# Query and key parts sent straight from SBUF to interleaved slots, without the DRAM copy, and a new instruction order

### Which function is being tuned?

```python
def attn(x, w_attn, w_proj):              # self-attention, causal
    qkv = x @ w_attn                       # 256 query columns, 16 key, 16 value
    att = einsum('bhqd,bkd->bhqk', q, k) / sqrt(16)
    att = softmax(where(causal, att, -inf))
    return (att @ v) @ w_proj
def xattn(x, ctx, Wq, Wkv, Wproj, q_gamma, k_gamma):
    q, k, v = heads(x @ Wq), heads(ctx @ Wkv)
    q, k = rmsnorm(q, q_gamma), rmsnorm(k, k_gamma)   # over the 16 dims of a head
    return (softmax(einsum('bhld,bhmd->bhlm', q, k) / 4) @ v) @ Wproj
def ffn(x, weights, scale, bias):
    return clip((x @ sign(weights).T) * scale + bias, -100, 100)
x = layernorm(x + attn(x)); x = layernorm(x + xattn(x, ctx)); x = layernorm(x + ffn(x))
```

### What does the change do?

- The DRAM copy goes. Each 16-partition slot is written by one SBUF-to-SBUF transfer of 128 KB straight from a part. The part's 128 partitions, two halves and 256 tokens are read in order, and the slot takes every sixth of the 96 partitions instead of 16 neighbouring ones. A slot is sent as soon as its part (high, mid or low) is there; before, all three parts were awaited together.
- The buffers of parts are doubled (alternating by `b`).
- To make that order right, the heads are reordered in the weights on the host (`halves`), the norm's views of queries and keys follow, and the mask column `kdrop` is built from `slot_of`. One gamma column now serves both halves, so the scaled copy and the subtraction of a key's high part are one instruction each, where they were two.
- Two memsets (`kaX`'s last rows, `vaX`) move from VectorE to GpSimd, and TensorE waits for constants only at the step that needs them.
- `ORDER` is new for every engine; SyncE's and TensorE's lists are shown.

```diff
-Q_RUNS = ((0, 0, 3), (3, 0, 2), (5, 0, 1))
-K_RUNS = ((0, 0, 1), (1, 0, 1), (2, 0, 2), (4, 1, 2))
-K_PART1, K_PART2 = 3 * HD, 5 * HD
+
+Q_SLOTS = ((0, 3, 5), (1, 4), (2,))
+K_SLOTS = ((0, 1, 2), (3, 4), (5,))
+K_PART1, K_PART2 = 3, 5
...
     "SP": """
-loadR@4 mX@6 loadX qSspill@2 weights:0@3 kXspill@5 qXspill@5 kXstack@5 qXstack@5 mS@3 store@8 loadC@3 qSstack@2
-weights:1@3
+loadR@4 kXstack:0@5 kXstack:1@5 qXstack:0@5 kXstack:2@5 qXstack:1@5 qXstack:2@5 mS@3 store@8 weights:1@3 loadC@3
+qSstack:0@2 qSstack:1@2 qSstack:2@2 weights:0@2 mX@5 loadX
 """,
     "PE": """
-maxS:7@2 maxS:8@2 x2T@6 qkX:13@5 qkX:14@5 qkX:15@5 maxS:9@2 maxS:10@2 t3S@3 maxS:11@2 ffn@6 qS pvX:1@5 mS@2 kv:0@3
-t1X:0@5 t1X:1@5 kv:1@3 maxX:0@4 qkS:0@2 maxX:1@4 t2X@5 maxX:2@4 maxX:3@4 qkS:1@2 qkS:2@2 maxX:4@4 maxX:5@4 t3X@5
-maxX:6@4 qkS:3@2 maxX:7@4 qkS:4@2 qkS:5@2 qkS:6@2 qkS:7@2 maxX:8@4 qkS:8@2 x1T@3 qkS:9@2 maxX:9@4 qkS:10@2 maxX:10@4
-maxX:11@4 maxX:12@4 qkS:11@2 maxX:13@4 q@3 maxX:14@4 maxX:15@4 pvS:0@2 vT@1 mX@4 kX@3 pvS:1@2 kvS maxS:0@1 maxS:1@1
-maxS:2@1 qkX:0@4 qkX:1@4 qkX:2@4 maxS:3@1 t1S:0@2 qkX:3@4 qkX:4@4 t1S:1@2 qkX:5@4 maxS:4@1 qkX:6@4 qkX:7@4 maxS:5@1
-qkX:8@4 qX@3 qkX:9@4 qkX:10@4 pvX:0@4 qkX:11@4 maxS:6@1 t2S@2 qkX:12@4
+qkX:11@5 qkX:12@5 maxS:8@2 x2T@6 qkX:13@5 maxS:9@2 qkX:14@5 qkX:15@5 pvX:0@5 qX@4 maxS:10@2 ffn@6 maxS:11@2 t3S@3 mS@2
+pvX:1@5 kv:0@3 qS t1X:0@5 kv:1@3 maxX:0@4 maxX:1@4 qkS:0@2 qkS:1@2 t1X:1@5 maxX:2@4 qkS:2@2 qkS:3@2 maxX:3@4 qkS:4@2
+t2X@5 maxX:4@4 maxX:5@4 qkS:5@2 qkS:6@2 maxX:6@4 t3X@5 qkS:7@2 qkS:8@2 maxX:7@4 qkS:9@2 maxX:8@4 maxX:9@4 maxX:10@4
+qkS:10@2 qkS:11@2 maxX:11@4 pvS:0@2 maxX:12@4 x1T@3 maxX:13@4 maxX:14@4 maxX:15@4 q@3 mX@4 kvS vT@1 kX@3 pvS:1@2
+maxS:0@1 maxS:1@1 qkX:0@4 qkX:1@4 qkX:2@4 maxS:2@1 t1S:0@2 maxS:3@1 qkX:3@4 qkX:4@4 qkX:5@4 maxS:4@1 t1S:1@2 qkX:6@4
+maxS:5@1 qkX:7@4 maxS:6@1 qkX:8@4 qkX:9@4 maxS:7@1 qkX:10@4 t2S@2
 """,
...
-    "qS_spilled": 16, "kX_spilled": 16, "qX_spilled": 16,
-    "qS_stacked": 16 * len(Q_RUNS), "qX_stacked": 16 * len(Q_RUNS), "kX_stacked": 16 * len(K_RUNS),
+    "qS_stacked": 16 * SLOTS, "qX_stacked": 16 * SLOTS, "kX_stacked": 16 * SLOTS,
...
-        qg = sb("qg", [P, DC])
-        kg = sb("kg", [P, DC])
-        gamma = sb("gamma", [P, DC])
+        qg = sb("qg", [P, 1])
+        kg = sb("kg", [P, 1])
+        gamma = sb("gamma", [P, 1])
         kdrop = sb("kdrop", [QK_ROWS, 2])
+        slot_of = sb("slot_of", [QK_ROWS, 2, HD])
...
-        partS = sb("partS", [P, PARTS, DC, T], BF16)
+        partS = [sb(f"partS{j}", [P, PARTS, DC, T], BF16) for j in range(2)]
...
-        kvraw = sb("kvraw", [P, TT, 2 * D])
+        kvraw = sb("kvraw", [P, 2, TT, D])
...
-        partX = {n: sb(n + "_parts", [P, PARTS, DC, T], BF16) for n in "kq"}
+        partX = {n: [sb(f"{n}_parts{j}", [P, PARTS, DC, T], BF16) for j in range(2)] for n in "kq"}
...
-            def spilling(tag, parts):
-                def emit(b, k):
-                    sp.wait_ge(signal[tag + "_low"], done(b, tag + "_low"))
-                    if b >= 1:
-                        sp.wait_ge(signal[tag + "_stacked"], done(b - 1, tag + "_stacked"))
-                    sp.dma_start(spill[tag].rearrange("a c p t -> p (a c) t"),
-                                 parts[:, :, :, :].rearrange("p a c t -> p (a c) t"))\
-                        .then_inc(signal[tag + "_spilled"], 16)
-                return emit
-
-            def stacking(tag, runs, dst, scores):
-                def emit(b, k):
+            def stacking(tag, parts, slots, dst, scores):
+
+                def emit(b, part):
                     if b >= 1:
                         sp.wait_ge(signal[scores], done(b - 1, scores))
-                    sp.wait_ge(signal[tag + "_spilled"], done(b, tag + "_spilled"))
-                    src = spill[tag].rearrange("a c (e h) t -> (a c e) h t", h=H)
-                    for slot, part, n in runs:
-                        sp.dma_start(dst[slot * HD:(slot + n) * HD, :, :], src[part * HD:(part + n) * HD, :, :])\
+                    ready = tag + ("_high", "_mid", "_low")[part]
+                    sp.wait_ge(signal[ready], done(b, ready))
+                    for slot in slots[part]:
+                        sp.dma_start(dst[slot:QK_ROWS:SLOTS, :, :],
+                                     parts[b % 2][:, part, :, :].rearrange("p c t -> p (c t)"))\
                             .then_inc(signal[tag + "_stacked"], 16)
                 return emit
...
-            pe.wait_ge(const_set, 7)
-            pe.wait_ge(ones_set, 6)
...
-                if b >= 1:
-                    act.wait_ge(signal["kX_spilled"], done(b - 1, "kX_spilled"))
-                else:
+                if b >= 2:
+                    act.wait_ge(signal["kX_stacked"], done(b - 2, "kX_stacked"))
+                if b == 0:
                     act.wait_ge(gamma_set, 1)
-                for c in range(DC):
-                    act.activation(partX["k"][:, 0, c, :], w[:, c * T:(c + 1) * T], ACT.Copy, scale=gamma[:, c:c + 1])\
-                        .then_inc(signal["kX_high"], 1)
+                act.activation(partX["k"][b % 2][:, 0, :, :], w[:, :].rearrange("p (c t) -> p c t", c=DC), ACT.Copy,
+                               scale=gamma[:, :]).then_inc(signal["kX_high"], 1)
 
...
-            dve.memset(kaX[QK_ROWS:ROWS, :, :].rearrange("p h t -> p (h t)"), 1.0).then_inc(ones_set, 1)
-            dve.memset(vaX[:, :, :, :].rearrange("p t h d -> p (t h d)"), 1.0).then_inc(ones_set, 1)
-            dve.wait_ge(const_set, 9)
+            dve.wait_ge(const_set, 11)
+            dve.tensor_reduce(kdrop[:, :], slot_of[:, :, :], AX.X, ALU.add).then_inc(ones_set, 1)
+            dve.wait_ge(ones_set, 5)
 
...
-                    dve.tensor_reduce(ss[n][:, :], squares[n][:, :, :].rearrange("p t (h d) -> p (t h) d", d=HD), AX.X,
+                    dve.tensor_reduce(ss[n][:, :].rearrange("p (a h) -> p a h", h=HC), squares[n][:, :, :].rearrange("p t (c d h) -> p (t c) h d", c=DC, d=HD), AX.X,
                                       ALU.add).then_inc(signal[n + "_ss"], 1)
...
-                    dve.tensor_tensor(normed[n][:, :, :].rearrange("p t (d h) -> p t h d", d=HD),
-                                      src.rearrange("p t (h d) -> p t h d", d=HD),
-                                      rs[n][:, :].rearrange("p (t h) -> p t h", t=TT).unsqueeze(3)
-                                      .to_broadcast([P, TT, H, HD]), ALU.mult).then_inc(signal[n + "_norm"], 1)
+
+                    dve.tensor_tensor(normed[n][:, :, :].rearrange("p t (c d h) -> p (t c) d h", c=DC, d=HD),
+                                      src.rearrange("p t (c d h) -> p (t c) d h", c=DC, d=HD),
+                                      rs[n][:, :].rearrange("p (a h) -> p a h", h=HC).unsqueeze(2)
+                                      .to_broadcast([P, TT * DC, HD, HC]), ALU.mult).then_inc(signal[n + "_norm"], 1)
...
-                for c in range(DC):
-                    sent = signal["kX_rest"] if c < DC - 1 else w.drained
-                    dve.scalar_tensor_tensor(restX["k"][:, c, :], w[:, c * T:(c + 1) * T], gamma[:, c:c + 1],
-                                             partX["k"][:, 0, c, :], ALU.mult, ALU.subtract).then_inc(sent, 1)
+                dve.scalar_tensor_tensor(restX["k"][:, :, :], w[:, :].rearrange("p (c t) -> p c t", c=DC), gamma[:, :],
+                                         partX["k"][b % 2][:, 0, :, :], ALU.mult, ALU.subtract).then_inc(w.drained, 1)
 
...
+            pool.wait_ge(const_set, 11)
+            pool.memset(kaX[QK_ROWS:ROWS, :, :].rearrange("p h t -> p (h t)"), 1.0).then_inc(const_set, 1)
+            pool.wait_ge(const_set, 12)
+            pool.memset(vaX[:, :, :, :].rearrange("p t h d -> p (t h d)"), 1.0).then_inc(const_set, 1)
+            pool.wait_ge(const_set, 13)
 
...
+    wkv = a["L0_xattn_Wkv"]
+
+    def halves(w):
+
+        return w.reshape(D, HC, DC, HD).transpose(0, 2, 3, 1).reshape(D, D)
+
     laid = {
         "xT": x.transpose(0, 2, 1).reshape(B * D, T),
         "x": x.reshape(B * T, D),
         "ctxT": ctx.transpose(0, 2, 1).reshape(B * D, T),
-        "w_q": w_attn[:, :D].reshape(D, H, HD).transpose(0, 2, 1).reshape(D, D),
-        "w_kv": np.concatenate([w_k] * SLOTS + [w_v] * 2, axis=1),
-        "w_proj": a["L0_attn_w_proj"], "wq": a["L0_xattn_Wq"], "wkv": a["L0_xattn_Wkv"],
+        "w_q": halves(w_attn[:, :D]),
+        "w_kv": np.concatenate([np.repeat(w_k, SLOTS, axis=1), w_v, w_v], axis=1),
+        "w_proj": a["L0_attn_w_proj"], "wq": halves(a["L0_xattn_Wq"]),
+        "wkv": np.concatenate([halves(wkv[:, :D]), wkv[:, D:]], axis=1),
         "wproj": a["L0_xattn_Wproj"], "q_gamma": a["L0_xattn_q_gamma"], "k_gamma": a["L0_xattn_k_gamma"],
         "ffn_wT": a["L0_ffn_weights"].T, "ffn_scale": a["L0_ffn_scale"], "ffn_bias": a["L0_ffn_bias"],
...
```

More of the change, by code:

```diff
@@ L50 @@
 """,
     "ACT": """
[L52 to L55, removed]
```

(89 more changed lines are left out.)

7 lines of the change are left out of this document (3 added, 4 removed).

### What did one profiled run look like?

One profiled execution on the slowest core, in us unless ns is written; L12 is line 12 of the kernel. 1 busy time (PEld: TensorE's weight loads), 2 busy tenths in 40 slices (PEclk: granted clock), 3 DMA queues, 4 the chain that ended last, 5 costly groups with the idle time before them and its releaser, 6 DMA issues. The chain is left out here.

```text
span 765.9 us, 15792 instructions
## 1 busy us (share of the span) xinstructions
PE 683.5 (89%) x5488; PEld 462.5 (60%) x5504; DVE 580.9 (76%) x1193; ACT 426.5 (56%) x865; POOL 340.7 (44%) x301
## 2 busy tenths in 40 slices
PE   4598789999999999999999999999999998967683
PEld 3354557576766766676757676676666665543342
DVE  4544687788989797979888897979797978574623
ACT  2135267675747575756667584747575756534040
POOL 1026463644537281827264553728182827352001
PEclk9679899999999999999999999999999999998675
DMA  4353545453555546463634354453646351606000
GB/s 143 84 132 63 135 91 136 87 123 75 129 111 112 133 91 140 101 129 84 145 84 126 84 133 105 112 133 78 142 88 139 71 130 39 131 8 134 7 14 27
DMA packets 68095, 77.18 MB, mean 101 GB/s; under 512 B 8113, under 2 KB 63153, under 8 KB 63409
## 3 DMA queue, kind: packets, MB, share of 16 engines
q1 hardware_dynamic: 68016, 76.18, 44.2%
HBM read 52.56 MB, written 23.07 MB: 99 GB/s over the span
## 5 line engine op out<-in xcount | busy, mean ns | idle before, releaser
L848 DVE TENSOR_REDUCE peakX<-work 128x2 f32<-128x512 f32 x256 | 161.1, 681 | 15.1 <-PE work L444 13.8
L712 ACT ACTIVATE ptX<-score 128x512 f32<-128x512 f32 x256 | 135.3, 615 | 10.0 <-PE score L481 9.9
L704 ACT ACTIVATE ptS<-score 128x512 f32<-128x512 f32 x192 | 100.3, 606 | 21.4 <-PE score L467 20.8
L1059 POOL TENSOR_SCALAR_AFFINE_SELECT ptS<-ptS 128x512 f32<-128x512 f32 (+1 forms) x96 | 83.6, 906 | 35.6 <-ACT ptS L704 35.6
L1090 POOL TENSOR_SCALAR ve<-mv 128x2 f32<-128x2 f32 x48 | 11.5, 241 | 192.2 <-DVE mv L944 192.1
L444 PE MATMUL work<-kaX,qaX 96*128 96x256 bf16 x512 | 86.0, 276 | 9.7 <-DMA qaX<-spill_qX 7.2
L834 DVE TENSOR_REDUCE peakS<-work 128x2 f32<-128x512 f32 x128 | 82.5, 683 | 16.0 <-PE work L425 14.6
L481 PE MATMUL score<-qaX,kaX 98*128 98x256 bf16 x512 | 84.7, 285 | 9.6 <-DMA qaX<-negX 8.3
L1072 POOL TENSOR_TENSOR q_rsq<-q_msq,halfpow 128x32 f32<-128x32 f32 x16 | 90.8, 5674 | 2.6 <-POOL q_msq L1067 0.4
L1072 POOL TENSOR_TENSOR k_rsq<-k_msq,halfpow 128x32 f32<-128x32 f32 x16 | 87.0, 5435 | 2.3
L444 PEld LDWEIGHTS work<-kaX,qaX 96*128 96x128 bf16 x512 | 48.4, 99 | 44.9 <-DMA qaX<-spill_qX 11.1
(11 more groups left out here) (117 smaller groups left out, 1328.4 us busy)
## 6 DMA issues: line engine op xcount, KB each, us to landing
kaX<-spill_kX SPq DMA_DIRECT2D x32, 256.0 KB, 4.7
spill_qS<-partS SPq DMA_DIRECT2D x16, 384.0 KB, 3.7
qaS<-spill_qS SPq DMA_DIRECT2D x16, 384.0 KB, 4.6
spill_kX<-k_parts SPq DMA_DIRECT2D x16, 384.0 KB, 2.7
spill_qX<-q_parts SPq DMA_DIRECT2D x16, 384.0 KB, 2.7
qaX<-spill_qX SPq DMA_DIRECT2D x16, 384.0 KB, 7.1
xT<-in_xT SPq DMA_DIRECT2D x16, 256.0 KB, 3.0
ctxT<-in_ctxT SPq DMA_DIRECT2D x16, 256.0 KB, 2.7
```

Source lines behind the costliest of these rows:

```text
L704: act.activation(dst.rearrange("p h q -> p (h q)"), score_of(b, "S", c)[:, :], ACT.Exp, scale=SCALE)\
L712: act.activation(ptX[:, kt, h:h + 2, :].rearrange("p h q -> p (h q)"), score_of(b, "X", c)[:, :], ACT.Exp, scale=SCALE).then_inc(signal["e ...
L848: dve.tensor_reduce(top[:, t, h:h + 2], w[:, :].rearrange("p (h k) -> p h k", h=2), AX.X, ALU.max).then_inc(w.drained, 1)
L1059: pool.affine_select(out=pt, in_=pt, compare_op=ALU.is_ge, fill=0.0, base=0, pattern=[[0, heads], [1, P]], channel_multiplier=-1).then_inc ...
```

### What were the times without the change?

| | before |
| --- | --- |
| median of 3 runs | 769.04 us (768.81 to 770.75) |
| the profiled execution's own time, and its span | 767.9 us, 765.9 us |
| TensorE (PE) busy | 683.5 us, 89% |
| VectorE (DVE), ScalarE (ACT), GpSimd (POOL) busy | 580.9, 426.5, 340.7 us |
| hardware DMA queue | 76.18 MB in 68016 packets, 44.2% of 16 engines |

### What did the forecast say?

The prediction took TensorE to set the time, with the removed DRAM copy bare only in fill and drain. Its terms, 4 + 2 + 4 + 4 = 14 us, gave 769 - 14 = 755 us, range 740 to 771 us.

### Faster or slower?

Run time went down by 4.3%.

The kernel after takes 735.66 us (median of 4 runs, 735.5 to 737.28), against 768.92 us for the kernel before in the same series: ratio 0.957, 95% interval 0.955 to 0.958, so 33.3 us faster. The profiled execution took 737.28 us, with a span of 735.6 us; before it was 767.9 us and 765.9 us.

A forecast was written before the change was run, and what follows sets the result against it.

The forecast's parts named there:

- TensorE sets the time: From 100 to 640 us TensorE is busy 524.59 of 540 us at full clock, and its matmuls stay as they are.
- In the full turns at most the idle time that the profile shows can be won: Full turns from 100 to 640 us: no more than TensorE's 15.4 us of idle can be won.
- 4 us in the full turns, for new lists and shorter VectorE work: Full turns: only 4 us counted, for reordered lists and shorter VectorE work, since slot waits hardly show there.
- 2 us at the start and 4 us for the first slots: Pipeline fill: TensorE starts about 2 us earlier without two memsets; early parts cut the 8.0 us query-slot wait by about 4 us.
- 4 us at the end: Pipeline drain: some 4 us of the longest wait for cross slots, 5.6 us, should go.
- The strongest way to the other side, slots that land late in full turns: TensorE waits about 1.5 us in each of some 15 full turns, making 777 us; slower by over 0.3%: chance 0.16.

### Why the forecast had the direction right and less than half of the size

The change made the kernel 33.3 us faster, from 768.92 to 735.66 us; the forecast was 755 us, 14 us faster, in a range of 740 to 771 us. The main cause is two gains of about 20 us each, of which the forecast saw only parts, less a cost that it did not see. Direct transfers into the slots, with the smaller edits that came with them, bring about 22 us under the old instruction lists: the kernel so made, with VectorE's sums of squares read as before the change, took 747.06 us. The new lists bring about 18 us more, to 729.17 us. The sums, which the change makes longer, take 6.5 us back.

The two gains differ in what they need. The new lists need the direct way: with them and the old way through DRAM the time is 906.44 us, since TensorE then waits 84.3 us for cross-query slots. (There each spill stood right before its own read and the parts had one buffer; the share of that in the loss is not shown.) The direct way gains without the new lists, but not with the longer sums: direct transfers, old lists and longer sums together took 770.62 us. High and mid parts sent early matter too: in the changed kernel with all six slots waiting for the low part, the time is 765.43 us.

The longer sums are a hidden term of the change. The new head order makes VectorE's two sums of squares per sequence read elements eight apart, 1.07 to 1.09 us instead of 0.67 us each. To measure that, two kernels let each sum read 16 neighbouring elements, which leaves out the norm's grouping by head but keeps the number of elements. This gives a table of two by two, each with direct transfers (the kernel before took 768.0 to 769.5 us in the series of these four):

| | sums of neighbouring elements | sums of elements eight apart |
| --- | --- | --- |
| old lists | 747.06 us | 770.62 us |
| new lists | 729.17 us | 735.66 us (the change) |

Under the old lists the longer sums take 23.6 us, all that was won; under the new ones 6.5 us. The spans of the profiled executions split in the same way, by stretch (us; each term is the difference of two profiled executions):

| | fill | ten full turns | rest and drain | sum |
| --- | --- | --- | --- | --- |
| direct transfers and the rest, old lists, short sums | -11.1 | -5.3 | -5.4 | -21.8 |
| new lists | -9.4 | -8.9 | 0.0 | -18.3 |
| longer sums | +1.5 | +6.8 | +1.5 | +9.8 |
| the change | -19.0 | -7.4 | -3.9 | -30.3 |

(The sums' term is 9.8 us here and 6.5 us by medians, because the profiled executions lie on either side of their medians. The eight projection matmuls that the new lists move behind the first cut are about 1.9 us of the -9.4 us, and belong to the rest.)

The prediction's points, one by one:

- *TensorE sets the time.* Right: in the ten full turns it is busy 98% before and 97% after.
- *In the full turns at most the idle time that the profile shows can be won.* As a bound it held, since ten turns gained 7.4 us, less than the 9.5 us of idle listed there; as an argument it failed. Over ten turns the listed idle did not fall (9.5 and 10.3 us), while busy time fell by 8.1 us with the same matmuls, because busy time held short stalls that the new lists remove: 80 self-score matmuls, each almost as long as before (384 and 379 ns), cover 25.5 us instead of 29.1 us. With direct transfers, old lists and short sums busy time is still 402.98 us; with the new lists and short sums it is 393.33 us. The Trainium skill's page "Perfetto Trace Analysis", in "Identifying the Most-Contended Engine", calls the matmuls' busy share a poor measure of how near a kernel is to its limit; the trace agrees, with 403.98 and 395.85 us busy for the same work.
- *4 us in the full turns, for new lists and shorter VectorE work.* This term was mis-sized, and in part for a wrong reason: ten of the full turns alone gave 7.4 us. VectorE's work did not get shorter: its busy time over the ten turns went from 356.81 to 358.83 us. The normalising steps shortened (queries from 1.03 to 0.69 us, keys from 1.60 to 1.05 us), and the sums gave it back, with a step of the self keys that now runs beside GpSimd's mask (0.46 to 1.10 us in most turns).
- *2 us at the start and 4 us for the first slots, and nothing more in the fill.* This is the step that failed most. The two terms were sized well as such: TensorE starts 1.2 us earlier and the first slot wait falls by 6.0 us. But the fill is 19.0 us shorter (about 17 us at the same work), not 6 us. TensorE's idle time there fell by 11.5 us, from 32.7 to 21.1 us, and its busy time by 7.5 us, from 140.7 to 133.3 us. With the old lists and short sums the fill is already 11.1 us shorter, of which 10.6 us are idle time. The new lists add 9.4 us, of which 8.3 us are busy time (1.9 us of it the moved projection), while the mean granted clock in the fill goes from 0.93 to 0.98 of its upper level (2.4 GHz). Between the kernels before and after it goes from 0.91 to 0.97, and the 80 self-maximum matmuls of the fill shorten from 310 to 274 ns each; what raised the clock was not tested apart from the lists. The forecast priced two waits, and neither the other idle time nor the clock. It treated the lists as a detail, though the diff replaces all of them; with about 18 us they are the largest part of what it missed.
- *4 us at the end.* Near: 3.9 us in the last stretch, or about 5.8 us with the moved projection counted there, and the last slot wait fell from 5.6 to 1.1 us.
- *The strongest way to the other side, slots that land late in full turns.* It did not come about: a slot lands 2.4 us after issue, and TensorE shows no wait for slots in the full turns. But the margin is thin. When all six slots wait for the low part, the time is 765.43 us and the cross-slot waits come to 13.7 us. Early sending is what keeps the rival away under these lists.

Why the lengthened sums cost so much under the old lists is seen in the order of VectorE's list. The query sum goes to GpSimd for a root that takes 5.4 us or more, and comes back for the normalising step, which VectorE meets in its list a fixed number of steps later. Two steps of VectorE in one full turn with direct transfers and old lists (start, us; the last bracket is idle time and who ended it):

```profile
402.02 1.09 DVE L974 TENSOR_REDUCE q_ssum<-q_squares 128x32 f32<-128x512 f32 x1
...
409.39 0.69 DVE L985 TENSOR_TENSOR q_normed<-qraw,q_rsq 128x512 f32<-128x512 f32 x1 [0.43 <-POOL q_rsq L1075]
```

VectorE stands still for the root, and all steps behind it come late. Over the run this wait grew to 18.7 us from 5.2 us before. The root itself also took longer in that kernel, a median of 6.31 us against 5.70 us with the short sums (and 5.70 us before); why was not tested. With the longer and then with the short sums (ns, least, median and most):

```profile
L1075 POOL TENSOR_TENSOR q_rsq<-q_msq,halfpow x16: 5425/6314/6317, 71.6 to 691.1; 128x32 f32<-128x32 f32 x16
L1075 POOL TENSOR_TENSOR q_rsq<-q_msq,halfpow x16: 5427/5703/6372, 70.5 to 666.3; 128x32 f32<-128x32 f32 x16
```

The two sums added 0.8 us per turn, and the full turn is 42.5 us against 40.8 us with the short sums (425.1 and 408.2 us over ten). The trace so shows the extra wait beside the extra work; that no other wait shares the 23.6 us was not tested.

What stays open is which of the many moves in the lists gives the 18 us. Moving only the query transposing later in the old lists gave 763.66 us instead of 770.62 us, and made new waits on VectorE, so it does not settle that. The doubled part buffers, the moved memsets, the joined instructions for a key's high part and the shorter normalising steps were not undone one by one either. They are within the 22 us, so how much of that is the direct transfers alone is not shown; VectorE's busy time over the ten turns is 7.5 us shorter in that kernel (349.31 against 356.81 us).

### What carries over to other kernels?

When a diff replaces the instruction lists along with a transfer, price each alone and both together: here each was worth about 20 us, and lists fitted to the short way were ruinous with the long one (906.44 us). A change of layout has a price at every engine that reads the new layout; look for the steps whose inner stride grows, and for the chain through another engine in which they stand. Look for the gain beyond the idle time that a profile lists: here TensorE's busy time held short stalls, and the clock in the fill was a term of its own.

### What did the runs show of the hardware?

A VectorE sum over elements eight apart (32 bytes) took 1.07 to 1.09 us where the same sum over neighbours took 0.67 us, for 128 partitions of 512 fp32 elements. The Trainium skill's page "SBUF — State Buffer", in the section "Door 1: The DMA port swizzle", says that SBUF has 16-byte lines and that each access to a new line pays a penalty; the trace agrees, with 1.09 against 0.67 us.

One VectorE step, the low part of the self keys (`kaS`), whose instruction the change leaves as it is, took 0.46 us before and 1.10 us after in most turns. The timeline after, first GpSimd and then VectorE:

```profile
217.76 2.13 POOL L1062 TENSOR_SCALAR_AFFINE_SELECT ptS<-ptS 128x512 f32<-128x512 f32 x2
```

```profile
219.07 1.10 DVE L818 SCALAR_TENSOR_TENSOR kaS<-midK,kdrop,restK 96x256 bf16<-96x256 bf16 x1
```

and before, where the same step runs beside GpSimd's root:

```profile
196.05 5.70 POOL L1072 TENSOR_TENSOR q_rsq<-q_msq,halfpow 128x32 f32<-128x32 f32 x1
```

```profile
195.99 0.46 DVE L823 SCALAR_TENSOR_TENSOR kaS<-midK,kdrop,restK 96x256 bf16<-96x256 bf16 x1
```

The new place in the list puts it beside GpSimd's mask, which ends at 219.89 us, 0.28 us before the step does; beside the root it keeps its length. Over the run, 15 of these steps ran beside the mask after, most at 1.10 us, and 13 beside the root before, at a median of 0.46 us. "SBUF — State Buffer" of the Trainium skill says in "SBUF: two separate sides" that GpSimd and VectorE share one port pair and that only there engines contend; the trace agrees for the mask (1.10 against 0.46 us).
